# MLP weights turned in steps of the last attention iterations, and the mask written ahead of the scores, in a fused early-fusion block

## The diff under test

The six steps in which an MLP weight is turned, rounded and split leave the head of the second part and become steps "mlp turn" 0 to 5 in the lists of the last two iterations; buffers and semaphores move into `Shared`. Steps 0 and 1 wait for the two score buffers to be free, the others for the step two before. In the maxima of the last 128 queries the mask matmul now comes first (it starts the accumulation) and the scores are added to it.

```diff
 PE_LAST
-     ("turn", 1), ("turn", 2), ("turnback", 0), ("turnback", 1), ("proj", 0), ("proj", 1)],
+     ("turn", 1), ("turn", 2), ("mlp turn", 0), ("turnback", 0), ("turnback", 1), ("mlp turn", 1), ("proj", 0),
+     ("proj", 1), ("mlp turn", 2), ("mlp turn", 3), ("mlp turn", 4), ("mlp turn", 5)],
     [],
 DVE_LAST
-     ("turnback", 0), ("turnback", 1), ("proj", 0), ("proj", 1)],
-    [("x2 stats",), ("x2 scale",), ("x2 y",), ("x2 t",), ("x2 q",)],
+     ("mlp turn", 0), ("turnback", 0), ("turnback", 1), ("mlp turn", 1), ("proj", 0), ("proj", 1)],
+    [("x2 stats",), ("mlp turn", 2), ("mlp turn", 3), ("x2 scale",), ("x2 y",), ("mlp turn", 4), ("x2 t",),
+     ("x2 q",), ("mlp turn", 5)],
 ACT_LAST
-     ("turnback", 0), ("turnback", 1)],
-    [("x2 norm",), ("x2 sq",)],
+     ("mlp turn", 0), ("turnback", 0), ("turnback", 1), ("mlp turn", 1)],
+    [("mlp turn", 2), ("mlp turn", 3), ("x2 norm",), ("mlp turn", 4), ("x2 sq",), ("mlp turn", 5)],
...
+            def mlp_low(i):                                    # VectorE
+                dve.wait_ge(shared.w_hi_done, i + 1)
+                for j, (whole, hi, lo) in enumerate(shared.w_out[i]):
+                    at = slice(shared.w_last, P) if j > 0 else slice(0, P)
+                    ins = take_lo(dve, lo[at], whole[at], hi[at])
+                ins.then_inc(shared.w_kept, 1)
...
+            def mlp_high(i):                                   # ScalarE
+                act.wait_ge(shared.w_turned, i + 1)
+                for whole, hi, lo in shared.w_out[i]:
+                    ins = act.activation(hi, whole, ACT.Copy)
+                if len(shared.w_out[i]) > 1:
+                    ins = act.activation(lo[0:shared.w_last], whole[0:shared.w_last], ACT.Copy)
+                ins.then_inc(shared.w_hi_done, 1)
...
+                mask_first = c == NC - 1
+
+                def mask(a):
+                    return pe.matmul(maxp[0:rows, a, 0:per * w].rearrange("p (h w) -> p h w", w=w)[:, :, q0:w],
+                                     identb[0:rows, 0:rows],
+                                     mask_qk[0:rows, 0:rows].unsqueeze(1).to_broadcast([rows, per, rows]),
+                                     start=mask_first, stop=not mask_first, skip_group_check=True)
+
                 for a in range(2):
+                    if mask_first:
+                        mask(a)
                     for x in range(per):
                         h = h0_ + a * per + x
-                        pe.matmul(..., start=x == 0, stop=False, skip_group_check=True)
-                    ins = pe.matmul(<the mask>, start=False, stop=True, skip_group_check=True)
+                        ins = pe.matmul(..., start=x == 0 and not mask_first,
+                                        stop=x == per - 1 and mask_first, skip_group_check=True)
+                    if not mask_first:
+                        ins = mask(a)
                 ins.then_inc(maxp_ready, 1)
...
+            def mlp_turn(m):                                   # TensorE
+                i, j = divmod(m, 2)
+                if m == 0:
+                    pe.wait_ge(expp_free, claims[EXPP])
+                    pe.wait_ge(h0_done, NI)
+                elif m == 1:
+                    pe.wait_ge(maxp_free, claims[MAXP])
+                else:
+                    pe.wait_ge(shared.w_kept, m - 1)
+                pe.wait_ge(shared.weights_in[i], 32 if i == 2 else 16)
+                # the transposes as before, into gu (j = 0) or turn_h (j = 1)
+                ins.then_inc(shared.w_turned, 1)
...
 second part, TensorE
-        pe.wait_ge(shared.maxp_free, claims[MAXP])
-        pe.wait_ge(shared.expp_free, claims[EXPP])
-        pe.wait_ge(shared.h0_done, n_images)
         pe.wait_ge(shared.attp_free, claims[ATTP])
         pe.wait_ge(shared.lin_free[0], claims[LIN])
-        # the six steps of transposes
-        pe.wait_ge(w_kept, len(W_OUT))
+        pe.wait_ge(shared.w_kept, len(shared.w_out))
         pe.wait_ge(cleared, 1)
```

More of the change, by code:

```diff
@@ L304, in active @@
         return k.it < 0
-    if kind == "mlp weights":
+    if kind in ("mlp weights", "mlp turn"):
         return True
@@ L436, in __init__ @@
         self.xq = [early.take(D) for _ in range(2)]
+        rounded, banks = Carver(self.rounded), Carver(self.banks)
+        self.wgu_hi, self.wgu_lo = (rounded.take(KD, 2 * FF) for _ in range(2))
+        self.wd_hi, self.wd_lo = (rounded.take(len(KH), D) for _ in range(2))
+        self.turn_h, self.gu = banks.take(2 * BANK), banks.take(3 * BANK)
+        self.w_turned, self.w_hi_done, self.w_kept = sem("w_turned"), sem("w_hi_done"), sem("w_kept")
+        half = FF // 2
+        self.w_last = FF - (len(KH) - 1) * P
+        self.w_room = room = (self.gu, self.turn_h)
+        self.w_out = [[(room[j][:, 0:2 * BANK].rearrange("p (a n) -> p a n", a=2)[:, :, 0:half],
+                        *(w[:, j, i * FF:(i + 1) * FF].rearrange("p (a n) -> p a n", a=2)
+                          for w in (self.wgu_hi, self.wgu_lo)))]
+                      for i in range(2) for j in range(KD)]
+        self.w_out += [[(room[a][:, 0:5 * P].rearrange("p (i n) -> p i n", n=P),
+                         *(w[:, 0:5, a * P:(a + 1) * P] for w in (self.wd_hi, self.wd_lo))),
+                        (room[a][:, 5 * P:6 * P], *(w[:, 5, a * P:(a + 1) * P] for w in (self.wd_hi, self.wd_lo)))]
+                       for a in range(2)]
 def phase_a(nc, ctx, block, shared, wq_rows, mlp_rows, xT, txt, w_tok, b_tok, w_qk, b_qk, w_v, b_v, w_o, b_o, h1_dram, xq_dram, w_mlp, wq_mlp):
@@ L1011, in body @@
                     weights_low()
+                elif step[0] == "mlp turn":
+                    mlp_low(step[1])
                 elif step[0] == "patches":
@@ L1116, in body @@
                     qk_out(step)
+                elif step[0] == "mlp turn":
+                    mlp_high(step[1])
                 elif step[0] == "part 1":
@@ L1125, in _ @@
         pe.wait_ge(weights_split, 1)
+        claims = collections.Counter(buffer for buffer, _ in psum_uses(NI).values())
         def body(k):
@@ L1188, in max_scores @@
                 rows = w - q0
+                mask_first = c == NC - 1
[4 more added lines that the diff above has]
+                                     start=mask_first, stop=not mask_first, skip_group_check=True)
                 for a in range(2):
+                    if mask_first:
+                        mask(a)
                     for x in range(per):
                         h = h0_ + a * per + x
[L1192 to L1198, removed]
+                        ins = pe.matmul(maxp[0:rows, a, x * w:(x + 1) * w], qst[other][0:ROWS, h, q0:w],
+                                        kst[other][0:ROWS, h, 0:w], start=x == 0 and not mask_first,
+                                        stop=x == per - 1 and mask_first, skip_group_check=True)
+                    if not mask_first:
+                        ins = mask(a)
                 ins.then_inc(maxp_ready, 1)
@@ L1285, in body @@
             body.step = 0
+            def mlp_turn(m):
[8 more added lines that the diff above has]
+                pe.wait_ge(shared.weights_in[i], 32 if i == 2 else 16)
+                room, src = shared.w_room[j], shared.w_nat[i]
+                if i < 2:
+                    for c in range(WC):
+                        at = (c // 4) * BANK + (c % 4) * WR
+                        ins = pe.transpose(room[:, at:at + WR], src[:, c, j * P:(j + 1) * P], ident[0:WR, 0:WR])
+                else:
+                    for c in range(len(KH)):
+                        ins = pe.transpose(room[:, c * P:(c + 1) * P], src[:, j, c * P:(c + 1) * P], ident[:])
+                ins.then_inc(shared.w_turned, 1)
             for step in steps_of(PE_ORDER, k):
@@ L1306, in body @@
                     v(step)
+                elif step[0] == "mlp turn":
+                    mlp_turn(step[1])
                 elif step[0] == "tok":
@@ L1343, in phase_b @@
     rounded, later, banks = Carver(shared.rounded), Carver(shared.probs), Carver(shared.banks)
-    wgu_hi, wgu_lo = (rounded.take(KD, 2 * FF) for _ in range(2))
-    wd_hi, wd_lo = (rounded.take(len(KH), D) for _ in range(2))
+    for _ in range(2):
+        rounded.take(KD, 2 * FF)
+    for _ in range(2):
+        rounded.take(len(KH), D)
+    wgu_hi, wgu_lo, wd_hi, wd_lo = shared.wgu_hi, shared.wgu_lo, shared.wd_hi, shared.wd_lo
     xqT_hi, xqT_lo = ([rounded.take(KD, P) for _ in range(2)] for _ in range(2))
@@ L1353, in phase_b @@
     sq = sb("sq_b", [P, FF], BF16)
-    turn_h, gu = banks.take(2 * BANK), banks.take(3 * BANK)
+    turn_h, gu = shared.turn_h, shared.gu
+    banks.take(5 * BANK)
     turn_x, down = (banks.take(BANK)[:, 0:D] for _ in range(2))
@@ L1361, in phase_b @@
     cleared = sem("cleared_b")
-    w_turned, w_hi_done, w_kept = sem("w_turned"), sem("w_hi_done"), sem("w_kept")
     x_turned, xT_hi_done, xT_lo_done = sem("x_turned"), sem("xT_hi_done"), sem("xT_lo_done")
@@ L1377, in tile @@
```

(10 more changed lines are left out.)

## The program it belongs to

```python
h = tok_ref(x, W, b)                       # patches (196 x 768) @ W.T + b
h = concatenate([h, txt], axis=1)          # (32, 324, 256)
h = h + attn_ref(layernorm(h), ...)        # causal softmax(q k / 4) v, 16 heads, @ Wo + bo
# the MLP
xq, wq = fp4_quant_dequant(layernorm(h)), fp4_quant_dequant(w)   # for gate, up and down
h = h + fp4_linear(silu(gate) * up, w_down)
```

## Baseline

| | before |
|---|---|
| time, median of 3 | 1686.41 us |
| profiled execution: time | 1686.46 us |
| profiled execution: span | 1684.7 us |
| PE busy | 1602.5 us (95%) |
| DVE busy | 1415.4 us (84%) |
| ACT busy | 937.8 us (56%) |
| POOL busy | 901.0 us (53%) |
| mean granted TensorE clock | 0.978 |
| chain that ended last | PE 89%, DVE 6%, ACT 1%, POOL 1%, issue 1% |

### Profiler output for the unedited kernel

How to read it: one execution, slowest core, us unless ns; L and a number is a source line. 1 busy time by engine, 2 the same in 40 slices (tenths; PEclk the granted TensorE clock), 3 DMA queues, 4 the chain that set the end, 5 groups by cost and what they waited for, 6 DMA issues and landing times.

```text
span 1684.7 us, 38169 instructions
## 1 busy us (share of the span) xinstructions
PE 1602.5 (95%) x14471; PEld 1350.1 (80%) x14471; DVE 1415.4 (84%) x2865; ACT 937.8 (56%) x1715; POOL 901.0 (53%) x1434
## 2 busy tenths in 40 slices
PE   4799999999999999999999998759999999999998
PEld 4688788878878878878887886448999999999997
DVE  4678888888888888888888887549999999999997
ACT  2466677677667667667766766433344334434343
POOL 5567767776776776777677676302222222222222
PEclk8999999999999999999999999769999999999999
DMA  4324324333343442433433332301211111121111
GB/s 140 101 80 131 118 91 121 114 108 105 118 120 96 126 119 86 129 113 100 115 115 112 101 108 86 81 28 53 63 57 61 60 61 60 57 63 58 60 57 48
DMA packets 139612, 152.52 MB, mean 91 GB/s; under 512 B 19238, under 2 KB 134566, under 8 KB 139430
## 3 DMA queue, kind: packets, MB, share of 16 engines
q1 hardware_dynamic: 139430, 150.08, 30.0%
HBM read 51.32 MB, written 34.01 MB: 51 GB/s over the span
## 4 chain that ended last, share of the span: by engine, by line
PE 89%; DVE 6%; issue 1%; ACT 1%; POOL 1%; DMA 0%; SPq 0%; POOLq 0%; DVEq 0%
PE banks L64 14%; PE banks L66 13%; PE banks L65 13%; PE banks L1571 10%; PE banks L1192 9%; PE banks L1244 9%; PE banks L1222 8%; PE banks L1195 4%; DVE maxima L878 4%; PE banks L1579 3%; PE banks L1256 2%; PE banks L1156 1%; PE banks L1267 1%; PE banks L1561 1%; DMA w_in<-in_w_mlp 0%
## 5 line engine op out<-in xcount | busy, mean ns | idle before, releaser
L64 PE MATMUL banks<-rounded 128*128 128x324 f32 (+3 forms) x1510 | 529.6, 351 | 16.4 <-POOL rounded L59 11.7
L878 DVE TENSOR_REDUCE maxima<-banks 128x2 f32<-128x648 f32 (+2 forms) x448 | 382.5, 854 | 133.6 <-PE banks L1195 128.8
L66 PE MATMUL banks<-rounded 128*128 128x324 f32 (+3 forms) x1510 | 480.4, 318 | 0.0
L65 PE MATMUL banks<-rounded 128*128 128x324 f32 (+3 forms) x1510 | 479.2, 317 | 0.0
L1075 ACT ACTIVATE probs<-banks 128x648 f32<-128x648 f32 (+2 forms) x512 | 336.7, 658 | 182.1 <-PE banks L1222 176.5
L753 POOL TENSOR_SCALAR_AFFINE_SELECT probs<-probs 128x256 f32<-128x256 f32 (+2 forms) x512 | 237.3, 472 | 207.6 <-ACT probs L1075 207.6
L64 PEld LDWEIGHTS banks<-rounded 128*128 128x128 f32 (+1 forms) x1510 | 272.9, 181 | 55.8 <-issue 20.6
L65 PEld LDWEIGHTS banks<-rounded 128*128 128x128 f32 (+1 forms) x1510 | 273.9, 181 | 13.8
L66 PEld LDWEIGHTS banks<-rounded 128*128 128x128 f32 (+1 forms) x1510 | 271.2, 180 | 14.2
L1192 PE MATMUL banks<-kst,qst 96*128 96x324 bf16 (+2 forms) x1536 | 246.0, 251 | 22.0 <-DVE maxima L878 18.9
L1420 POOL TENSOR_TENSOR probs<-probs 128x64 f32<-128x64 f32 x81 | 24.0, 296 | 421.2 <-DVE probs L1480 421.2
(11 more groups left out here) (112 smaller groups left out, 2770.7 us busy)
## 6 DMA issues: line engine op xcount, KB each, us to landing
qst<-parts SPq DMA_DIRECT2D x192, 162.0 KB, 2.9
kst<-parts SPq DMA_DIRECT2D x192, 162.0 KB, 2.7
early<-in_xT SPq DMA_DIRECT2D x32, 588.0 KB, 4.3
early<-xq_dram SPq DMA_DIRECT2D x81, 128.0 KB, 2.0
probs<-h_dram SPq DMA_DIRECT2D x81, 128.0 KB, 2.2
out_rows<-probs SPq DMA_DIRECT2D x81, 128.0 KB, 1.7
h_dram<-h_rows SPq DMA_DIRECT2D x32, 256.0 KB
xq_dram<-x_n SPq DMA_DIRECT2D x32, 256.0 KB
```

The source lines that it names most:

```text
L64: pe.matmul(dst, a[0], b[0], start=start, stop=False)
L65: pe.matmul(dst, a[0], b[1], start=False, stop=False)
L66: return pe.matmul(dst, a[1], b[0], start=False, stop=stop)
L878: dve.tensor_reduce(maxima[half][0:rows, c, h:h + nh].rearrange("p (a h) -> p a h", a=2), src, AX.X, ALU.max).then_inc(maxp_free, 1)
```

## Measured

The kernel needs nearly the same time, 0.44% less.

The changed kernel takes 1679.91 us (median of 6 runs, 1676.73 to 1681.62) against 1686.43 us beside it: a ratio of 0.9956, 95% interval 0.9943 to 0.9969, or 6.5 us less by the medians. The forecast was 1678.6 us.

What follows compares the result with a forecast made beforehand. A chain of quantising, then weight splits, was taken to hold TensorE's start of the MLP part. From 1686.4 us, 6.8 at this boundary and 1 for the mask were subtracted: 1678.6 us, range 1673.5 to 1684.

Steps and rivals of the forecast that it cites:

- The chain, not TensorE's work, holds the start of the MLP part.: Between attention and MLP parts: TensorE waits 10.14 us on the last image's quantising and the weight splits behind it on DVE.
- The steady stream behind it moves as a whole.: After the first token tile of the MLP part: TensorE runs steadily, so all of it starts 6.8 us earlier.
- The splits delay the chain by 0.9 us.: Boundary chain: about half a 0.89 us split falls on the last projection and half on the quantising, 0.9 us added.
- The mask order is worth 1 us, at most 3.: Fp32 products behind the mask: about 0.05 us saved in two of eight groups per image; at most 3 us, 1 counted.
- A score load behind a mask too short to hide it costs 13 us.: Mask-first groups: one more exposed score load each, 0.05 us, 13 us in all, giving 1692 us; chance of slower 0.04.

## Review

### Why the prediction was right, and which of its steps missed

**The main cause.** Most of the gain comes from the place of the MLP weights' splits in VectorE's order. In the kernel before they stood behind the last image's FP4 quantising; the first tile of the MLP part was transposed 8.07 us after that quantising's last multiply, and is now transposed 0.61 us after it: 7.46 us. With the turning (the transposes of the weights) and splitting moved and the mask left as it was, the kernel took 1677.56 us against 1687.02, ratio 0.9949 (0.9937 to 0.9960). With TensorE's new order kept but the splits (and ScalarE's later roundings) put back behind the quantising, the gap was 8.2 us and the ratio 0.9998 (0.9988 to 1.0008). Together these two runs isolate it. A second, smaller part comes from TensorE's clock in the last projection, and the prediction did not have it.

**"The chain, not TensorE's work, holds the start of the MLP part."** Right. TensorE waited 10.14 us before and still waits 7.96 us afterwards, for the quantising that remains. What is gone is the work behind that wait: before, the wait ended at 1113.23 us, and the rest of the turning, rounding and splitting took until the first tile at 1122.01.

**"The steady stream behind it moves as a whole."** Right: from the first tile to the end 562.7 us in both profiled executions.

**"The splits delay the chain by 0.9 us."** Half of this was right, and next to it a term was missing. The prediction charged half a split of 0.89 us to the last projection and half to the quantising. Ahead of the projection that is about what it cost: from VectorE's last write of the attention output to the first product it took 2.17 us in a second execution of the unchanged kernel and 2.53 in the changed one, both with these transposes at the full clock, 0.36 us more. The quantising grew by 0.18 us only (11.77 to 11.95 us from its statistics to its multiply), because the inserted steps ran while VectorE waited for ScalarE and POOL. Left out on the other side was the hand-over from POOL to TensorE, 0.25 us from the end of the memset (1116.23) to the first tile (1116.48).

**A term put at nothing: the clock of the last projection.** The sum took the projection as unchanged. From its first product to the statistics it took 4.67 us before, at a granted clock of 0.50, and 2.84 after, at 1.00: 1.83 us less, more than the splits cost. All three kernels in which the first two steps of weight transposes stand ahead of the projection have 2.84 or 2.85 us, also the one whose splits stayed last, and all five traces without that have 4.26 to 4.68. The added transposes stand where TensorE had idled: ahead of the transposes of the attention output it waited 0.89 us before and 0.29 after. That they keep the clock up is what all eight traces say, and since the clock differs between executions, eight are no proof. With the turning moved alone the first tile started 8.6 us earlier in the trace, where 6.8 had been forecast.

**"The mask order is worth 1 us, at most 3."** The mechanism was right, the count of groups was not, and the time does not show it. Behind a 128-column mask the next fp32 product lost 50 ns (0.80 against 0.75 us over group and product), and behind a 324-column score it does not. Three of an image's eight groups gain it, those followed by a product of three terms with 128 columns of weights. Two give it back at once: TensorE's wait for VectorE's maxima rises, by 3.0 us over 87 to 1012 us. So one group an image is left, where the prediction had two. An iteration shortens by 60 ns, 1.68 us over that stretch. Yet with the mask order alone the kernel took 1687.5 us against 1687.02, ratio 1.0009 (0.9997 to 1.0022). A likely part of the reason is that the pipeline's start varies between executions by more than this: the unchanged kernel reached 87 us 3.09 us later in a second trace than in its first, at a granted clock of 0.84 instead of 0.90. With the mask order changed only after the start, the ratio was 0.9992 (0.9983 to 1.0000). The executions of each kernel fall into two groups with a gap near 1688 us: 10 of 40 of the unchanged kernel lie above it, 5 of 12 with the mask order changed everywhere, 4 of 12 with it changed after the start. Below the gap the last has a median 1.7 us under the unchanged kernel's (1685.48 against 1687.2), but the kernel with the order changed everywhere has none of it (1687.31 against 1686.75). Why that is so stays open. So the whole measured gain is the moved turning and splitting, and the mask's part cannot be told from zero.

**"A score load behind a mask too short to hide it costs 13 us."** It did not happen. With the mask first the starts of mask and score lie 60 ns apart (690.07 and 690.13), and before they lay 60 ns apart too for the second head of a group (688.84 and 688.90). Those rows of before already held the answer: a bf16 load hides behind 128 columns, the longer fp32 load does not.

So the total of 1678.6 us came within 1.3 us of 1679.91 partly by luck. The forecast took 6.8 us at the boundary and 1 us from the mask. Measured were 7.5 us from the gap, 0.2 lost in the quantising, 1.4 us (with the turning moved alone) to 2.6 us (in the changed kernel) won ahead of it by the clock, the splits' cost taken off, and nothing provable from the mask. In the changed kernel's trace a slower start and a lower clock before 1090 us, which the unchanged kernel shows in its second execution too, took 6 us away again.

### What to carry to other kernels

Where two parts of a kernel meet, look which engine's program order, not which engine's work, holds the first instruction of the second part: preparation that needs only idle slots belongs in the waits of the chain that ends the first part. A saving on the busiest engine counts only in those places where it does not wait for another engine right afterwards; find the places by the idle brackets in a steady iteration. And a saving of 0.1% needs the trace as well as the time: here the first 87 us alone differ by 3 us between two executions of one kernel.

### What the runs showed of the hardware

TensorE's granted clock moves between its two levels, 2.4 GHz (1.0 in the rows) and 1.2 GHz (0.5), at moments that differ between executions of one kernel. The unchanged kernel had a mean of 0.90 over its first 87 us in one execution and 0.84 in another, at the cost of 3.09 us. The Trainium skill, in "TensorE: Matmul & The Clock Gate", Part 1, says that the window by which activity is judged runs free and does not start with the kernel, so the point of change varies from run to run. The two traces of one program agree with that.

The kernel has a part in it as well. At the last projection the clock was at the upper level in all three traces where weight transposes filled TensorE's idle time ahead of it, and started at the lower one in all five others. The same products started 0.12 us apart in the first case and 0.21 in the second.

Weight loads differ in what hides them. At the full clock a bf16 load of 128 columns, recorded at 0.10 us, costs nothing behind a matmul of 128 columns whose start-to-start distance is 0.06 us; an fp32 load of 128 columns, recorded at 0.19 us, costs 0.05 us there and nothing behind 324 columns (0.14 us). The recorded durations of the matmuls show neither: the fp32 product behind the score was recorded at 0.39 us instead of 0.36 although it was the cheaper one. What counts is the distance between starts.
